# Writing the tanh and its product in place in the PSUM bank of a GRU's new gate

## The edit

The tanh writes its result over its input in the new-gate bank instead of into `Ng` in SBUF. The product `(z - 1) * n` reads that bank and writes it in place instead of writing `Take` in SBUF; the difference reads the bank. `Take` is no longer allocated. Since the bank is in use until the difference is done, TensorE waits for `d_h` (the difference) instead of `d_n` (the tanh) before it writes the bank for the unit after the next.

```diff
-        Take = carve(128, 2, T)
...
 # VectorE, finish_unit
                 dve.wait_ge(d_z, unit(g, s, l))
                 dve.wait_ge(d_n, unit(g, s, l))
-                v.scalar_tensor_tensor(out=Take[:, b, :], in0=Zg[:, b, :], scalar=1.0, in1=Ng[:, b, :],
+                new_bank = banks[3 * b + 2][:, 0:T]
+                v.scalar_tensor_tensor(out=new_bank, in0=Zg[:, b, :], scalar=1.0, in1=new_bank,
                                        op0=ALU.subtract, op1=ALU.mult).then_inc(d_take, 1)
                 dve.wait_ge(d_take, unit(g, s, l))
                 dve.wait_ge(d_keep, unit(g, s, l))
-                v.tensor_tensor(Hd[:, l, :], Keep[:, b, :], Take[:, b, :], ALU.subtract).then_inc(d_h, 1)
+                v.tensor_tensor(Hd[:, l, :], Keep[:, b, :], new_bank, ALU.subtract).then_inc(d_h, 1)
...
 # ScalarE, tanh_of
-                a.activation(Ng[:, b, :], banks[3 * b + 2][:, 0:T], ACT.Tanh, bias=bias_i[:, 2:3]).then_inc(d_n, 1)
+                new_bank = banks[3 * b + 2][:, 0:T]
+                a.activation(new_bank, new_bank, ACT.Tanh, bias=bias_i[:, 2:3]).then_inc(d_n, 1)
...
 # TensorE, group
-                        for k, (used, from_readout) in enumerate(((d_r, d_gate), (d_z, d_q), (d_n, d_n))):
+                        for k, (used, from_readout) in enumerate(((d_r, d_gate), (d_z, d_q), (d_h, d_h))):
 
                             if q >= 2 or k == 2:
                                 need(pe, used, g * GU + (q - 1))
```

## The program it belongs to

```python
h = jnp.maximum(_layernorm(x, axis=-1), 0.0)      # features of all nodes
for _ in range(3):
    a = segment_sum((h @ W_et[etype] + b_et)[src], dst)   # zero for most nodes
    gi = a @ W_ih.T + b_ih
    gh = h @ W_hh.T + b_hh
    r = sigmoid(ir + hr)
    z = sigmoid(iz + hz)
    n = tanh(in_ + r * hn)
    h = (1.0 - z) * n + z * h
gate = sigmoid(concatenate([h, features], axis=1) @ i_w.T + i_b)
out = x + gate * (h @ j_w.T + j_b)
```

## The kernel as it stood

| what | before |
|---|---|
| time, median of 3 | 2850.95 us |
| span of the profiled execution | 2851.2 us |
| VectorE busy in the span | 2276.1 us (80%) |
| TensorE matmuls busy | 2158.0 us (76%) |
| GpSimd busy | 1918.2 us (67%) |
| ScalarE busy | 1353.5 us (47%) |

### Its profile

How to read it: one execution, slowest core, us unless ns; L and a number is a source line. 1 busy time by engine, 2 the same in 40 slices (tenths; PEclk the granted TensorE clock), 3 DMA queues, 4 the chain that set the end, 5 groups by cost and what they waited for, 6 DMA issues and landing times. The chain is left out here.

```text
span 2851.2 us, 39448 instructions
## 1 busy us (share of the span) xinstructions
PE 2158.0 (76%) x8534; PEld 1451.6 (51%) x8534; DVE 2276.1 (80%) x3764; ACT 1353.5 (47%) x2329; POOL 1918.2 (67%) x1753
## 2 busy tenths in 40 slices
PE   5887777877787777778784565555997999687886
PEld 3655555555555555555562333333664566444553
DVE  6887888888888888888883777775997899566664
ACT  4665656566665666656672232322554344222222
POOL 4456777677776777767755777765774776477775
PEclk9999999999999999999996666667998999888998
DMA  3435434443343333333332434431221222111111
GB/s 111 123 116 101 98 101 117 110 110 103 94 115 112 112 104 97 112 112 112 108 94 85 114 110 115 112 105 38 57 57 45 49 60 57 40 40 49 47 49 42
DMA packets 263790, 251.76 MB, mean 88 GB/s; under 512 B 67113, under 2 KB 203330, under 8 KB 263739
## 3 DMA queue, kind: packets, MB, share of 16 engines
q1 hardware_dynamic: 203490, 206.22, 25.5%
q0 software_dynamic: 59200, 44.60, 7.2%
q10 hardware_dynamic: 1048, 0.40, 0.1%
HBM read 84.79 MB, written 166.80 MB: 88 GB/s over the span
## 5 line engine op out<-in xcount | busy, mean ns | idle before, releaser
L764 POOL TENSOR_TENSOR arena<-arena 128x500 f32<-128x500 f32 x300 | 381.1, 1271 | 383.3 <-ACT arena L1300 310.5
L1504 PE MATMUL bank<-parts,Whh_part 128*128 128x500 f32 x900 | 390.1, 433 | 237.4 <-DVE parts L466 179.1
L858 POOL DMA_INDIRECT work<-h_rows,row_stage x300 | 402.6, 1342 | 139.7 <-POOL row_stage L855 71.1
L1497 PE MATMUL bank<-parts,Whh_part 128*128 128x500 f32 x900 | 391.8, 435 | 36.0 <-ACT arena L1276 35.5
L1498 PE MATMUL bank<-parts,Whh_part 128*128 128x500 f32 x900 | 364.2, 405 | 0.0
L1504 PEld LDWEIGHTS bank<-parts,Whh_part 128*128 128x128 f32 x900 | 179.5, 199 | 348.2 <-DVE parts L466 218.1
L1035 DVE TENSOR_TENSOR arena<-arena 128x500 f32<-128x500 f32 x300 | 279.8, 933 | 85.8 <-POOL arena L764 76.3
L811 POOL DMA_INDIRECT arena<-h_rows,row_stage x200 | 256.5, 1283 | 93.7 <-issue 49.0
L1031 DVE SCALAR_TENSOR_TENSOR arena<-arena 128x500 f32<-128x500 f32 x300 | 309.2, 1031 | 2.3 <-ACT arena L1276 0.6
L1300 ACT ACTIVATE arena<-bank,bias_g 128x500 f32<-128x500 f32 x300 | 204.0, 680 | 191.3 <-POOL arena L764 66.8
L1613 PE MATMUL bank<-work,Wet 128*128 128x500 f32 x600 | 273.8, 600 | 24.1 <-DVE work L1176 24.1
(11 more groups left out here) (197 smaller groups left out, 5192.6 us busy)
## 6 DMA issues: line engine op xcount, KB each, us to landing
h_rows<-arena SPq DMA_DIRECT2D x100, 448.0 KB
h_rows<-arena SPq DMA_DIRECT2D x200, 224.0 KB
arena<-in_x SPq DMA_DIRECT2D x100, 224.0 KB
out<-arena SPq DMA_DIRECT2D x100, 224.0 KB
h_rows<-work SPq DMA_DIRECT2D x75, 224.0 KB
work<-slot_type SPq DMA_DIRECT2D x25, 250.0 KB, 4.2
work<-slot_dst SPq DMA_DIRECT2D x24, 250.5 KB, 3.5
h_rows<-zero_rows SPq DMA_DIRECT2D x25, 224.0 KB
```

What stands on the lines that cost most here:

```text
L764: p.tensor_tensor(Keep[:, l % 2, :], Zg[:, l % 2, :], Fd[:, par * LANES + l, :] if s == 0 else Hd[:, l, :], ALU.mult).then_inc(d_keep, 1)
L858: p.indirect_dma_start(HG[:, b, j * D:(j + 1) * D], None, h_rows[t], bass.IndirectOffsetOnAxis(ap=row_stage[:, b, 0, j:j + 1], axis=0),).t ...
L1497: m.matmul(out_bank, Whh_part[:, 0, k, :], high, start=True, stop=False)
L1504: m.matmul(out_bank, Whh_part[:, 0, k, :], low, start=False, stop=True).then_inc(d_mm, 1)
```

## Timing with the edit

Run time went down by 4.3%.

The changed kernel takes 2726.86 us (median of 4 runs, 2716.61 to 2738.11) against 2851.18 us before: ratio 0.9566, 95% interval 0.9534 to 0.9598, so it is 4.3% or 124 us faster. The profiled execution took 2719.2 us.

What follows compares the result with a forecast made beforehand. It took VectorE as the dense stage's busiest engine (1,307 of 1,560 us). Of 0.545 us freed a unit it kept 0.3 net, 300 x 0.3 = 90 us off 2,851: 2,762 us, between 2,705 and 2,825.

Steps and rivals of the forecast that it cites:

- The mechanism as predicted: Dense stage, VectorE: all-SBUF operations are stretched beside GpSimd elementwise work (difference 1.62 us against 0.67); a PSUM operand prevents it.
- The freed time: VectorE's product with z - 1 and difference shorten to about 0.73 and 0.69 us: 0.545 us a unit, 164 us over 300.
- The lost lead: TensorE can no longer write the next new-gate product before the difference; the bank comes free after it, not after the tanh.
- the new loop: Three matmuls (0.85 us), product, take, difference (2.1) and hand-overs (0.3): about 3.25 us, matmuls mostly hidden by VectorE's other work.
- The net gain: Dense stage: of the 0.545 us freed a unit, 0.3 us reaches the end, 90 us over 300 units.
- The even gain a unit: Dense stage: the net gain taken as 0.3 us for each of 300 units.
- The cap of "at most 0.4 us": Units with statistics, now 3.66 us, can give at most 0.4, since ScalarE's five operations there take about 3.2 us.
- The side not taken: TensorE's hold at the new-gate bank delays following gates, ScalarE and GpSimd: 0.4 us a unit lost, about 2,970 us; slower: 0.08.
- the normalisation would stay stretched: Dense stage, VectorE: the normalisation keeps being stretched by GpSimd, so not all freed time reaches the end; no size given.

## Looking back

### Why the prediction was right, and which terms were off

**The main cause.** The kernel became 4.3% faster (2851.2 to 2726.9 us) because VectorE's product `(z - 1) * n` and difference `Keep - Take` no longer read both sources from SBUF, and so no longer wait for GpSimd's elementwise operations: the product fell from 1031 to 672 ns, the difference from 933 to 675, 300 times each. VectorE's busy time in the dense stage fell by 166 us, from 1290.0 to 1123.7, and its idle time there grew by 34. Two results pin the cause. With GpSimd's two large operations cut to 8 of 500 columns, the unchanged code took 675 and 679 ns for the two with everything in SBUF, and the change, made on top, cost 56 us (2594.8 to 2651.2) instead of saving 124. And with the product's two sources back in SBUF, only its result in PSUM, the product took 1085 ns and the kernel 1.0018 (1.0008 to 1.0028) of the time before: the gain was gone. (In that kernel the tanh writes to SBUF again as well; it took 675 ns against 646, 9 us over 300 units, which is far too little to be the cause.)

**The mechanism as predicted: right, but stated too widely.** The prediction said that operations with all operands in SBUF are stretched and that any PSUM operand frees them. The trace shows the two engines taking turns: 75 differences of the kernel before began beside a large GpSimd operation, all took 1.6 us, and they ended 0.53 to 0.54 us after it. But the product that only wrote to PSUM kept its 1085 ns, so the rule is about sources. The Trainium skill, "SBUF — State Buffer", section "Who interferes with whom", has the same rule: a VectorE instruction with two SBUF inputs contends with a GpSimd instruction that reads SBUF, and one with at most one SBUF input (outside the two-port modes) does not. The runs agree: 1085 ns with two SBUF sources and a PSUM result, 672 with one SBUF source. The prediction also left out the other direction, in which VectorE's operations held GpSimd's: a split of GpSimd's took 1.74 us beside the product and takes 1.27 with nothing to wait for, and its ten statistics operations of a group took 7.69 us before and 5.51 after.

**The freed time: 0.545 us a unit predicted, 0.617 measured.** The new durations were taken as 0.73 and 0.69 us from the first product (734 ns) and the residual add (677 ns). The product took 672 ns, as its free SBUF form did (675): one source in PSUM added nothing here. 0.359 + 0.258 = 0.617 us, 185 us in all.

**The lost lead: right in kind, and the new loop well estimated.** TensorE may write the new-gate bank only after the difference, so three matmuls, first product (the one with the reset gate), product and difference run in a circle. The prediction gave 3.25 us; the trace has 3.15, and units 1 to 7 of a group now all take 3.16 to 3.42 us, where they took 2.63 to 5.80. TensorE waits 124.1 us for the difference, and VectorE's idle time before the first product grew from 56.9 to 161.7 us. The wait alone, put in the kernel before, cost 27 us (ratio 1.0095); with GpSimd's large operations made small it cost 67 us. That it costs less beside them fits with what it does to the difference, which it moves away from GpSimd's work: with the wait alone the difference fell to 729 ns, and its wait for Keep from 76.3 us to 2.4.

**The net gain: the mis-sized terms.** The prediction took 0.3 us a unit, 90 us; the dense stage gave 131.7 us, 0.44 a unit. Half of the miss is the freed time (185 us for 164), the other half what was deducted from it: 0.245 us a unit, 73 us, where 53 were lost. Of these 53, the trace has 34 as added idle time of VectorE: +104.8 us before the first product, -75.5 before the difference (85.8 to 10.3), and +5 at its other operations. The remaining 19 lie in slightly longer operations (the first product +3.3, the normalisation +4.0) and in the overlap of neighbouring records. The wait before the difference was not in the sum. It was almost wholly a wait for Keep (76.3 us), and nearly all of it stood in unit 7 of a group, 3.18 us each time, behind GpSimd's statistics. It is no gain of its own beside the cost of the loop: with the later TensorE wait alone it fell to 2.4 us as well, and that kernel was slower. The two waits belong in one sum.

**The even gain a unit: wrong.** Of the 5.57 us that a group of twelve units gained, units 0 and 1 gave 2.56 (the product had been held there for over 2 us), units 2 to 4 gave 1.34, units 5 to 7 together 1.60 and units 8 to 11 gave 0.07. That an even 0.3 us a unit came as near as it did is in part luck. The cap of "at most 0.4 us" for units with statistics failed too: unit 2 gave 0.37, but units 3 and 4 gave 0.48 and 0.49. It rested on five ScalarE operations of 0.6 to 0.7 us, added up to 3.2 us; but the records of neighbouring operations overlap, and in the kernel before a unit with the same five had taken 2.63 us. What ends the gain at 3.16 us is the new loop.

**Why the gain is nearly one to one.** With the loop closed, its operations are on the path. From the kernel with only the wait changed to the one whose difference also read PSUM, the difference fell by 54 ns, 16 us over 300 units, and the time by 0.8%, 22 us. From there to the whole change the product fell by 413 ns, 124 us, and the time by 4.5%, 129 us. The product carries most of the gain. Freeing it alone, with TensorE waiting only for the product, already gave 104 us, though the difference then collided more (1033 ns).

**The side not taken.** The prediction's way to a slower kernel, TensorE's hold delaying each unit by 0.4 us, 120 us in all, did occur in part, but not at that size: units 5 and 6 went from 2.72 and 2.63 us to 3.16, and unit 8 from 6.28 to 6.83. The rest of the group gained more than that. That the normalisation would stay stretched was right: 199.9 us before, 203.9 after, and 116.9 with GpSimd's operations small.

### What to carry to other kernels

Where GpSimd and VectorE both do elementwise work, look at VectorE's operations that read two SBUF tensors: if their mean is far above their minimum and the long ones end a fixed time after a GpSimd operation, give one source a place in PSUM; moving only the result there does nothing. Count the longer use of the bank as a loop of its own, and compare its length with the units of now: units that were faster than the loop become slower. In the sum, list the waits before the stretched operations as well, and book them together with the waits of the new loop, since one can take the place of the other. And look at GpSimd's own operations beside them: they are held too, and what stands behind them waits.

### What the runs showed of the hardware

A VectorE operation held by GpSimd is held for what is left of GpSimd's operation: in the kernel before, the held differences ended 0.53 to 0.54 us after it, and the held products of the kernel where only the result lay in PSUM mostly 0.54 to 0.55. With two GpSimd operations one behind the other, the hold covered both (2.70 us for a product that takes 0.67).

In the other direction GpSimd waits. A split that began 0.03 us after a product took 1.74 us where 1.27 is normal, and the mean of GpSimd's splits fell from 1629 to 1262 ns with the change. The first operation of GpSimd's statistics (125x16) took 711 ns in the mean before and 237 after.

An operation with one tensor source in SBUF can be held too: the normalisations with scalars per partition (125x128) took 389 ns in the mean beside small GpSimd operations and 590 to 647 beside large ones. Gathers and scatters issued by GpSimd hold these, but not the differences. With GpSimd's other operations small, 19 normalisations took over 0.7 us, each beside one indirect DMA instruction of GpSimd (1.7 us) and each ending 0.02 us after it; 98 differences of the kernel before that ran beside such instructions alone took 683 ns in the mean.

The first product, with its sources in a bank and in SBUF, took 734 to 746 ns in all runs.
